# Causal attention's outputs in plain fp32 in two column halves of TensorE's array, the masks added by VectorE, and the MLP written out with the output stored inside it

## The edit

The values are kept once, in fp32, and the transposed probabilities are copied once, in fp32. The output product over key tiles takes even key tiles in array columns 0 to 63 and odd ones in 64 to 127, so two partial sums stand in the two halves of the partitions; ScalarE copies the first and VectorE adds the second. VectorE adds the mask to the scores ahead of the maximum. In the MLP the loops are written out, the hidden stage that the loop computed past the end is gone, and the second layer's stage also adds its 512 tokens to the output and stores them.

```diff
-            def three(out, w_hi, w_lo, x_hi, x_lo, stop=True):
+            def three(out, w_hi, w_lo, x_hi, x_lo):
 
                 pe.matmul(out, w_hi, x_hi, start=True, stop=False)
                 pe.matmul(out, w_hi, x_lo, start=False, stop=False)
-                return pe.matmul(out, w_lo, x_hi, start=False, stop=stop)
+                return pe.matmul(out, w_lo, x_hi, start=False, stop=True)
...
                 rows = slice(P * t, P * t + P)
                 for k0 in range(0, P * (t + 1), CH):
                     k = slice(k0, min(k0 + CH, P * (t + 1)))
-                    mm = three(sc[s][:, k], qh[qs][:, rows], ql[qs][:, rows], kh[ks][:, k], kl[ks][:, k],
-                               k.stop < rows.stop)
-                mm = pe.matmul(sc[s][:, rows], m.identr[:, :], m.nat[:, :], start=False, stop=True)
+                    mm = three(sc[s][:, k], qh[qs][:, rows], ql[qs][:, rows], kh[ks][:, k], kl[ks][:, k])
                 mm.then_inc(sc_ready[s], 1)
 
             def turn(n, u, l):
 
                 before = (u - 1 if l < 2 else u - 2)
                 done = NPARTS * n + parts(before % NP4, l)[-1] + 1
-                pe.wait_ge(pl_ready, done if before < 0 else done + NPARTS)
+                pe.wait_ge(pt_ready, done if before < 0 else done + NPARTS)
                 for k in parts(u, l):
                     _, _, t, j0, j1, at = PARTS[k]
                     src = p32[PAIRED[u].index(t)][u % 2]
                     for j in range(j0, j1):
                         mm = pe.transpose(turned[l][:, P * (at + j - j0):P * (at + j - j0) + P], src[:, P * j:P * j + P],
                                           m.ident[:, :])
-                mm.then_inc(pt_ready, 1)
+                mm.then_inc(turned_ready, 1)
...
             def outputs(tiles, h, r):
 
                 for x, t in enumerate(tiles):
                     b = 0 if t >= 4 else 1
                     for j in range(t + 2):
+                        half = slice(DH * (j % 2), DH * (j % 2) + DH)
                         cols = slice(0 if j <= t else P, 2 * P)
                         to = slice(2 * P * x + cols.start, 2 * P * x + cols.stop)
-                        w = v[r][:, j, h, :, :].rearrange("p a d -> p (a d)")
-                        pe.matmul(po[:, to], w, ph[b][:, j, cols], start=(j == 0), stop=False)
-                        mm = pe.matmul(po[:, to], w, pl[b][:, j, cols], start=False, stop=(j == t + 1))
+                        mm = pe.matmul(po[half, to], v[r][:, j, h, :], pt[b][:, j, cols], start=(j < 2), stop=(j >= t),
+                                       skip_group_check=True)
+                    if t == 0:
+                        mm = pe.matmul(po[DH:P, 2 * P * x:2 * P * x + P], v[r][:, 1, h, :], a.none[:, :], start=True, stop=True,
+                                       skip_group_check=True)
                 mm.then_inc(pv_done, 1)
...
-                    act.activation(v[r][:, 2 * c:2 * c + 2, :, 0, :],
-                                   src[:, :].rearrange("p (t h d) -> p t h d", t=2, h=SLOT), ACT.Copy, scale=QKV_C)\
-                       .then_inc(vh_ready, 1)
+                    act.activation(v[r][:, 2 * c:2 * c + 2, :, :].rearrange("p t h d -> p (t h d)"), src[:, :], ACT.Copy, scale=QKV_C)\
+                       .then_inc(v_ready, 1)
...
-            def high_parts(n, u, l):
-                act.wait_ge(pt_ready, len(LOADS) * n + LOADS.index((u, l)) + 1)
+            def take_turned(n, u, l):
+                act.wait_ge(turned_ready, len(LOADS) * n + LOADS.index((u, l)) + 1)
                 for k in parts(u, l):
                     _, _, t, j0, j1, at = PARTS[k]
                     src = turned[l][:, P * at:P * (at + j1 - j0)].rearrange("p (j w) -> p j w", w=P)
-                    act.activation(half_block(ph, t, j0, j1), src, ACT.Copy).then_inc(ph_ready, 1)
+                    act.activation(half_block(pt, t, j0, j1), src, ACT.Copy).then_inc(pt_ready, 1)
 
             def take_out(count, which, e):
 
                 act.wait_ge(pv_done, count)
-                for rows, to in ((slice(0, DH), oh), (slice(DH, P), ol)):
-                    dst = to[DH * e:DH * e + DH, :].rearrange("p (a w) -> p a w", w=2 * P)[:, which, :]
-                    ins = act.activation(dst, po[rows, :].rearrange("p (a w) -> p a w", w=2 * P), ACT.Copy)
-                ins.then_inc(out_taken, 1)
+                dst = oh[DH * e:DH * e + DH, :].rearrange("p (a w) -> p a w", w=2 * P)[:, which, :]
+                act.activation(dst, po[0:DH, :].rearrange("p (a w) -> p a w", w=2 * P), ACT.Copy).then_inc(oh_ready, 1)
...
                             if u % 2 == 0:
-                                next_exp(n, u, 1, e)
-                                for l in loads(u):
-                                    high_parts(n, u, l)
                                 if u == 0:
                                     take_out(2 * n + 1, slice(1, 3), 1 - e)
                                 else:
                                     act.wait_ge(ot_ready, n + 2)
                                     take_out(2 * n + 2, slice(0, 4, 3), e)
+                                next_exp(n, u, 1, e)
+                                for l in loads(u):
+                                    take_turned(n, u, l)
                             else:
-                                high_parts(n, u, 0)
+                                take_turned(n, u, 0)
+                                take_turned(n, u, 1)
                                 next_exp(n, u, 1, e)
-                                for l in loads(u)[1:]:
-                                    high_parts(n, u, l)
+                                take_turned(n, u, 2)
...
+            def add_out(count, which, e):
+
+                dve.wait_ge(oh_ready, count)
+                dst = oh[DH * e:DH * e + DH, :].rearrange("p (a w) -> p a w", w=2 * P)[:, which, :]
+                dve.tensor_tensor(dst, dst, po[DH:P, :].rearrange("p (a w) -> p a w", w=2 * P), ALU.add).then_inc(out_taken, 1)
...
                 dve.wait_ge(sc_ready[s], NP4 * n + u + 1)
+                dve.tensor_tensor(sc[s][:, w - P:w], sc[s][:, w - P:w], m.nat[:, :], ALU.add).then_inc(masked[s], 1)
+                dve.wait_ge(masked[s], NP4 * n + u + 1)
                 dve.tensor_reduce(nm[:, s, u % 2:u % 2 + 1], sc[s][:, 0:w], AX.X, ALU.max, negate=True).then_inc(mx_ready[s], 1)
...
-            def low_parts(n, u, l):
-                dve.wait_ge(ph_ready, NPARTS * n + parts(u, l)[-1] + 1)
-                for k in parts(u, l):
-                    _, _, t, j0, j1, at = PARTS[k]
-                    src = turned[l][:, P * at:P * (at + j1 - j0)].rearrange("p (j w) -> p j w", w=P)
-                    dve.tensor_tensor(half_block(pl, t, j0, j1), src, half_block(ph, t, j0, j1).bitcast(F32),
-                                      ALU.subtract).then_inc(pl_ready, 1)
...
                                 projected(u)
+                                if u == 0:
+                                    add_out(2 * n + 1, slice(1, 3), 1 - e)
+                                else:
+                                    add_out(2 * n + 2, slice(0, 4, 3), e)
...
+            def normalise(n, e):
                 rows = slice(DH * e, DH * e + DH)
                 pool.wait_ge(out_taken, 2 * n + 4)
-                pool.tensor_tensor(oh[rows, :], oh[rows, :], ol[rows, :], ALU.add).then_inc(summed, 1)
-
-            def normalise(n, e):
-                rows = slice(DH * e, DH * e + DH)
-                pool.wait_ge(summed, n + 2)
                 pool.wait_ge(rb_in, 16 * n + 32)
                 pool.tensor_tensor(ot[rows, :], oh[rows, :], rb[rows, :], ALU.mult).then_inc(ot_ready, 1)
...
+            def down(n):
+                if n >= 2:
+                    pe.wait_ge(z_done, 2 * n - 2)
                 for j in range(NHID):
                     pe.wait_ge(u_ready, NHID * n + j + 1)
-                    mm = pe.matmul(y_ps[half][:, :], w2[0:ms[j], j, :], u[0:ms[j], half, j, :], start=(j == 0), stop=(j == NHID - 1))
+                    mm = pe.matmul(y_ps[n % 2][:, :], w2[0:ms[j], j, :], u[0:ms[j], n % 2, j, :], start=(j == 0), stop=(j == NHID - 1))
                 mm.then_inc(y_ready, 1)
 
-            hidden(0, 0, 0, True)
-            with pe.Fori(0, B) as b:
-
-                hidden(2 * b + 1, 1, b, False)
-                down(2 * b, 0)
-                hidden(2 * b + 2, 0, (b + 1) & (B - 1), False)
-                down(2 * b + 1, 1)
+            hidden(0)
+            for n in range(N):
+                if n + 1 < N:
+                    hidden(n + 1)
+                down(n)
...
-            dve.sem_inc(z_done, 2)
-            gate(0, 0)
-            with dve.Fori(0, B) as b:
-                gate(2 * b + 1, 1)
-                add_to_z(2 * b, 0, b)
-                dve.wait_ge(y_ready, 2 * b + 1)
-                gate(2 * b + 2, 0)
-                add_to_z(2 * b + 1, 1, b)
...
+            def finish(n):
+
```

(159 more changed lines are left out.)

18 lines of the change are left out of this document (2 added, 16 removed).

## What the kernel has to compute

```python
# causal attention: 16 heads of size 64, 4 batches, so 64 (batch, head) pairs
a = a + relative_causal(pos_scores)
mask = jnp.tril(jnp.ones((s, s), dtype=bool))
a = jax.nn.softmax(jnp.where(mask, a, NEG_INF), axis=-1)
o = jnp.einsum('bnqk,bnkh->bqnh', a, v).reshape(b, s, n * h)
out = o @ (out_kernel * (fan_in * fan_out) ** (-0.25)) + out_bias
...
# MLP of each of the two layers (HID = 341)
h = h @ w1 + b1
a, g = jnp.split(h, 2, axis=-1)
h = a * jax.nn.gelu(g, approximate=False)
x = x + h @ w2 + b2
...
x = x + gb * _L0_ffn_ref(h, ...)
```

## The kernel as it stood

| | before |
|---|---|
| device time, median of 3 runs | 2253.99 us (2253.02 to 2257.05) |
| profiled execution | 2255.16 us |
| span of its profile | 2253.2 us |
| mean granted TensorE clock | 0.97 |
| busy: PE / DVE / ACT / POOL | 2096.9 / 1737.6 / 1668.8 / 1003.2 us |
| busy from 600 to 1200 us: PE / DVE / ACT / POOL | 600.0 / 467.9 / 451.9 / 288.4 us |

### Its profile

One profiled execution on the slowest core, in us unless ns is written; L12 is line 12 of the kernel. 1 busy time (PEld: TensorE's weight loads), 2 busy tenths in 40 slices (PEclk: granted clock), 3 DMA queues, 4 the chain that ended last, 5 costly groups with the idle time before them and its releaser, 6 DMA issues. The chain is left out here.

```text
span 2253.2 us, 42871 instructions
## 1 busy us (share of the span) xinstructions
PE 2096.9 (93%) x15863; PEld 1747.1 (78%) x15863; DVE 1737.6 (77%) x2953; ACT 1668.8 (74%) x4110; POOL 1003.2 (45%) x690
## 2 busy tenths in 40 slices
PE   5699999999999999999999996599998889999987
PEld 3499999999999999899999993477776457777734
DVE  4777778778777777877777773599996669999755
ACT  2477777777777777777777775699997449999842
POOL 2544444554444454444454442555553115555410
PEclk9799999999999999999999998699999899999988
DMA  5000001100011000011000103011110001111000
GB/s 182 20 18 15 10 16 27 24 17 15 11 20 29 17 16 15 12 26 22 18 15 15 19 18 115 17 32 30 30 30 18 0 15 25 34 30 30 23 0 37
DMA packets 96220, 59.91 MB, mean 27 GB/s; under 512 B 71202, under 2 KB 79820, under 8 KB 95444
## 3 DMA queue, kind: packets, MB, share of 16 engines
q1 hardware_dynamic: 96020, 57.25, 10.7%
HBM read 34.16 MB, written 6.55 MB: 18 GB/s over the span
## 5 line engine op out<-in xcount | busy, mean ns | idle before, releaser
L829 DVE TENSOR_TENSOR plA<-turned,phA 128x512 fp32r<-128x512 f32 (+3 forms) x512 | 285.3, 583 | 244.0 <-ACT phA L739 243.0
L725 ACT ACTIVATE p32A<-scA,nm 128x896 f32<-128x896 f32 (+3 forms) x257 | 245.9, 957 | 224.1 <-DVE nm L816 223.3
L887 POOL TENSOR_TENSOR qh<-qf,zero 128x512 fp32r<-128x512 f32 x130 | 135.4, 1041 | 608.9 <-DVE qf L789 608.9
L739 ACT ACTIVATE phA<-turned 128x512 fp32r<-128x512 f32 (+3 forms) x512 | 251.7, 517 | 70.4 <-PE turned L579 70.4
L816 DVE TENSOR_REDUCE nm<-scA 128x1 f32<-128x896 f32 (+3 forms) x257 | 261.2, 1016 | 9.2 <-PE scA L567 9.2
L579 PE MATMUL turned<-ident,p32A 128*128 128x128 f32 x1664 | 243.9, 275 | 0.0
L1192 ACT ACTIVATE pb_l<-s_ps_l,nm_l,r_l 128x128 f32<-128x128 f32 x512 | 228.8, 468 | 13.1 <-DVE nm_l L1335 10.9
L591 PE MATMUL po<-phA,vhl 128*128 128x256 f32 (+1 forms) x902 | 221.0, 283 | 0.0
L1380 POOL TENSOR_TENSOR pb_l<-pb_l,rs_l 128x512 f32<-128x512 f32 x128 | 160.3, 1252 | 128.7 <-DVE rs_l L1341 128.7
L592 PE MATMUL po<-plA,vhl 128*128 128x256 f32 (+1 forms) x902 | 214.1, 282 | 0.0
L579 PEld LDWEIGHTS turned<-ident,p32A 128*128 128x128 f32 x1664 | 181.4, 141 | 16.9 <-issue 16.9
(11 more groups left out here) (214 smaller groups left out, 6296.8 us busy)
## 6 DMA issues: line engine op xcount, KB each, us to landing
rb<-denominators SPq DMA_DIRECT2D x64, 256.0 KB, 4.0
vs_l<-v_l SPq DMA_DIRECT2D x126, 128.0 KB, 2.3
split_weights<-whl SPq DMA_DIRECT2D x2, 2048.0 KB, 7.0
wts<-split_weights SPq DMA_DIRECT2D x10, 384.0 KB, 4.2
X<-in_xT_dram SPq DMA_DIRECT2D x1, 2048.0 KB
tab_of<-in_rot_dram SPq DMA_DIRECT2D x2, 1024.0 KB
out_dram<-X SPq DMA_DIRECT2D x4, 512.0 KB
w<-in_qkv_dram SPq DMA_DIRECT2D x1, 1536.0 KB, 7.3
```

Of the source, the lines that this page charges most:

```text
L725: act.activation(p32[s][u % 2][:, 0:w], sc[s][:, 0:w], ACT.Exp, bias=nm[:, s, u % 2:u % 2 + 1], accum_out=den[:, e, t:t + 1]).then_inc(exp ...
L739: act.activation(half_block(ph, t, j0, j1), src, ACT.Copy).then_inc(ph_ready, 1)
L829: dve.tensor_tensor(half_block(pl, t, j0, j1), src, half_block(ph, t, j0, j1).bitcast(F32), ALU.subtract).then_inc(pl_ready, 1)
```

## Expected

The prediction took TensorE to bound the causal attention. Masks 32, transposes 13, MLP stages 8 and output sum 11 us, with outputs unchanged, summed to 64 us less, so 2190 us, range 2155 to 2222.

## Timing with the edit

New time over old: 0.9759, so faster.

The kernel after takes 2201.39 us (median of four runs, 2199.92 to 2202.29) against 2255.52 us before (four runs, 2253.02 to 2258.54). The ratio is 0.9759, 95% interval 0.9742 to 0.9776: 54 us less. The span of its profile is 2199.5 us, the mean granted clock 0.971, as before (0.970).

What follows compares the result with a forecast made beforehand.

Steps and rivals of the forecast that it cites:

- TensorE sets the pace in the attention: Causal attention: TensorE's busy time fills the 600 us stretch, about 19.8 us a head, so its time a head counts.
- Two column halves at 1.8-fold overlap make the outputs cost what they did: Attention output products: fp32 passes alternating between column halves cost 4.2 to 4.4 us a head, about 4.3 before: no change.
- strongest way to slower: Attention outputs: halves do not overlap at 256 columns; 3.4 us more a head, 218 us, about 2410 us; slower 0.08.
- The masks save 0.5 us a head, 32 us: Causal attention: eight mask products a head leave TensorE, some 0.06 us each, 32 us over 64 heads.
- Transposes then wait for ScalarE's copy alone, 0.2 us a head, 13 us: Causal attention: TensorE's transposes need only ScalarE's copy, not VectorE's subtractions; saves 0.2 us a head, 13 us.
- VectorE's relief: Attention: VectorE loses 12 subtractions a head (near 6.4 us), gains mask and output additions (near 3.7 us), getting looser.
- The MLP drops a ninth hidden stage, 8 us: MLP: a ninth hidden stage at each layer's end goes, 18 products of 0.23 us, 4.2 us, twice: 8 us.
- the output sum hides, 11 us: Kernel end: the output sum, eight operations of 1.28 us behind the last block, mostly hides; 11 us with the barrier.

## Looking back

### Why the prediction was mostly right, and where its sum was off

**The main cause.** The forecast was 2190 us (2155 to 2222), and 2201 us were measured, 54 us less where 64 us were forecast. The largest part is the mask. Eight products a head of the identity with the mask left TensorE, which is busy in the whole attention, and went to VectorE. With these products alone put back the kernel took 0.9922 of the time before instead of 0.9759, so they are worth 37 us of the 54, give or take 5 us. With the MLP part alone the kernel took 0.9909, 20.5 us less. The rest of the attention's change, the new output products and the low parts gone, costs or saves nothing that can be measured while the masks are on TensorE (0.9922 with it, 0.9909 without it).

**TensorE sets the pace in the attention.** This was right. It is busy in all of 600 us before and after, and in the attention of before the view of waits names no other engine that it waited for in these 600 us.

**Two column halves at 1.8-fold overlap make the outputs cost what they did.** Right. A 256-column pass in fp32 takes 0.22 us where only one half has work, and 0.12 us on average when products of the two halves alternate, the price of an fp32r product of that width before. The size was a little low: 4.6 us a head after where 4.2 to 4.4 us were forecast, but the calls of before also took 4.7 us where 4.3 us were summed. The forecast's strongest way to slower, that wide fp32 streams would not run side by side, did not come. With all key tiles but one put into one half the attention grew by 124 us, in a single run. The Trainium skill, in "TensorEngine Tiling (Array Packing)", section "When to Use Tiling", gives "LHS free dimension is 64 → 2× column tiling". This trace agrees within a sequence, for fp32 passes of 256 columns: two start together every 0.22 us. Over a whole call it is 0.22 / 0.12, near 1.8-fold, as the last pass of a call is followed only 0.31 us later.

**The masks save 0.5 us a head, 32 us.** The mechanism was right, with a condition that the forecast did not have (next paragraph). The size was 37 us, give or take 5 us (0.58 us a head). In the timelines some of these products of 128 columns keep TensorE for 0.12 us instead of 0.06 us, and a product of 512 columns behind one holds it for 0.29 us instead of 0.23 us.

**Transposes then wait for ScalarE's copy alone, 0.2 us a head, 13 us.** This is the step that failed. TensorE's transposes did not wait for the low parts: the waits before, from 600 to 1200 us, name no other engine, so nothing could be given back. With the low parts gone, the outputs in plain fp32 and the masks still on TensorE, the attention took 1271.7 us, against 1272.5 us with the attention unchanged, and the output products' own time is nearly the same in both (4.6 and 4.7 us a head). VectorE's relief of 2.5 us a head (2.7 us forecast) had another use. It is what lets the masks pay in full. Moved alone, onto a VectorE that still made the low parts, they cost 20 us (ratio 1.0090). Left out altogether, they were worth 17 us with the low parts and 42 us without them (0.9922 against 0.9737). The low parts thus hold back some 25 us, but only once the mask products have left TensorE, and what then waits are the weight loads of the output products (14.5 us in the 600), not the transposes. So the gain of 37 us needs both halves of the attention's change, and the forecast summed them as if each stood by itself.

Forecast and result then meet: 64 us, less 13 us for this term, plus 5 us for the masks and 1.5 us for the MLP, less 3 us between 0.9922 and 0.9909, is 54.5 us. The 5, 1.5 and 3 us are no larger than the uncertainty of the runs.

**The MLP drops a ninth hidden stage, 8 us; the output sum hides, 11 us.** Right in sum: 19 us forecast, 20.5 us measured with this part alone. In the traces the end shrank by 9.8 us. The layers shrank by 11.1 us, of which two hidden stages of 4.2 us explain 8.4 us. No run here shows what gave the other 2.7 us.

**What the forecast did not have.** The stretch behind the attention is 3.6 us longer. The new output products do not explain it: it is as long in the two runs with the output products of before in which the masks were moved alone or left out (64.8 and 64.7 us), and short with the MLP alone (61.3 us). What goes with its length is TensorE's clock. The stretch in the kernel before, in the kernel after, and in the kernel before without the mask (start and end, length, busy us of PE, PEld, DVE, ACT and POOL with counts; the granted clock is the third number from the end):

```profile
1381.40:1442.00 60.60, 32.51 (x85) 13.54 (x84) 25.53 (x40) 37.96 (x53) 25.18 (x12) 0.77 0.32 100
1345.00:1409.20 64.20, 34.78 (x85) 14.86 (x86) 29.01 (x42) 38.33 (x55) 25.66 (x12) 0.73 0.28 94
1363.00:1427.70 64.70, 37.16 (x85) 15.23 (x84) 29.02 (x42) 38.44 (x55) 25.63 (x12) 0.69 0.28 94
```

The short ones (60.6 and 61.3 us) have a mean granted clock of 0.77, the long ones 0.69 to 0.73. That the clock is the cause, and why it differs, no run shows.

### What to carry to other kernels

Before counting what an engine's relief is worth, look for the bounding engine's waits on it: where there are none, the relief is worth nothing by itself, and only buys room for work taken from the bounding engine. Two changes that use the same room must be priced together: moving the masks alone lost 20 us, and with the low parts gone it gained 37 us. Products with 64 weight columns can be sent to the two column halves in turn; then, in this kernel, plain fp32 at two passes costs as much as a high and a low product in fp32r, and the copies and subtractions that split the operand fall away.

### What the runs showed of the hardware

Three things were not expected in this size. First, the overlap of the halves depends on the order: with the same 40 passes, but 32 of them in one half, the call with 16 such passes in a row went from 1.82 to 2.90 us. Second, a change to the halves and back has a price: the first output pass starts 0.31 us after a 512-column product (703.00 to 703.31) where 0.23 us is the usual step. Behind the output products the weight loads of the transposes stand idle for 0.38 us with no engine named, and that is why such idle time before the transposes rose from 15.8 us to 40.0 us in 600 us. What these changes cost the kernel was not tried alone. Third, the weight loads keep pace although both halves use all 128 rows: 15 loads of 64 columns, one for each pass, start and end within 1.54 us beside the passes. The Trainium skill, in "TensorE: Matmul & The Clock Gate", section "The mechanism" under "What overlaps and what doesn't", says that a weight load overlaps with matmuls in flight only when the row group differs. This trace does not bear that out. The row group is the same and only the column half differs, and a pass of 0.22 us starts every 0.12 us on average with a weight load for each. In full-array products of the MLP a load also runs beside a pass, with the rows and columns the same (start us, us):

```profile
2185.29 0.40 PE L1413 MATMUL b_m<-HH,w1l_of 128*128 128x512 f32 x1
2185.29 0.19 PEld L1411 LDWEIGHTS b_m<-HH,w1h_of 128*128 128x128 f32 x1
```

Here the measurement decides.
